# Unit, norm and projection as one pipeline, with the parts of the target rows made by VectorE in its loop

## What was changed

The first two blocks become one. Within the unit's loop GpSimd computes 1 / sqrt(variance + 1e-5) of each quad by a power and one step of refinement, and clears most of `sums`; TensorE projects the result before it is normalised (the rows of the projection's weight have their mean taken out beforehand, so the node mean drops out), ScalarE scales the projection by that root and casts the first part, and VectorE normalises the quad of three rounds ago and makes the other two parts of the quad of four rounds ago. The second turn of the normalised features is gone. The target list is turned, four blocks at a time, in rounds 3 to 6. Stores of rows and parts and the first loads of the edge loop are issued from this block. x is turned two rounds ahead where it was one, with one PSUM bank for each kind of transpose where there were two. In the edge loop's preparation VectorE makes two small constants first, clears less of `sums`, and ScalarE starts on the constants alone; ScalarE's scaling of the nodes moves from ahead of the loop to behind it.

```diff
                     pe.wait_ge(weights_in, 64)
                     pe.wait_ge(select_done, 1)
-                    for i in range(8):
+                    for i in (0, 2, 3, 4, 5, 6, 7, 1):
+                        if i == 1:
+                            pe.wait_ge(centred, 3)
                         pe.transpose(w_ps[:, i, :], raw[:, i, :], ident[:]).then_inc(w_turned, 1)
                     pe.wait_ge(heads_done, 2)
...
                     dve.memset(ext[:], 0.0).then_inc(ext_done, 1)
+                    dve.wait_ge(weights_in, 64)
+                    dve.tensor_reduce(far[:, 0:1], raw[:, 1, :], AX.X, ALU.add).then_inc(centred, 1)
+                    dve.wait_ge(centred, 1)
+                    dve.tensor_scalar(far[:, 0:1], far[:, 0:1], -1.0 / D, None, ALU.mult).then_inc(centred, 1)
+                    dve.wait_ge(centred, 2)
+                    dve.tensor_scalar(raw[:, 1, :], raw[:, 1, :], far[:, 0:1], None, ALU.add).then_inc(centred, 1)
                     whole_tile = 16 * (1 + (br > 0))
                     dst_w = tiles_i[0:ROWS, 1, :, :]
...
+                    sp.dma_start(dst_f[:], dst_rows).then_inc(d_in, 16)
+                    col, at_edge = column(sp, 0), edges_at(sp, 0)
+                    load_first(sp, 0)
+                    for h in range(2):
+                        load_idx(sp, h, at_edge)
+                    for n in range(NQ):
+                        sp.wait_ge(normed, QUAD * n + QUAD)
+                        sp.dma_start(rows_q[:, tiles_of(n), D:2 * D], nodes[:, tiles_of(n), :]).then_inc(rows_out, 16)
+                        sp.wait_ge(p_copied, n + 1)
+                        sp.dma_start(rows_q[:, tiles_of(n), 0:D], proj[:, tiles_of(n), :]).then_inc(rows_out, 16)
+                        if n >= 2:
+                            sp.wait_ge(cut, 3 * (n - 1))
+                            sp.dma_start(parts_q[:, tiles_of(n - 2), :, :], split[:, tiles_of(n - 2), :, :]
+                                         ).then_inc(parts_out, 16)
+                        if n == TURN_AT + ROUNDS_D - 2:
+                            sp.wait_ge(d_copied, copied_by(ROUNDS_D - 1))
+                            sp.dma_start(dst_row[:, 0:full_b * P * P].rearrange("o (b p e) -> p (o b) e", p=P, e=P),
+                                         d_row[:, 0:full_b, :]).then_inc(d_out, 16)
+                            sp.dma_start(dst_row[:, full_b * P * P:full_b * P * P + last_m * P]
+                                         .rearrange("o (p e) -> (o p) e", e=P), d_row[0:last_m, full_b, :]
+                                         ).then_inc(d_out, 16)
+                        if n == NQ - 4:
+                            sp.wait_ge(d_out, 32)
+                            for h in range(2):
+                                load_dst(sp, h, col)
+                    for n in (NQ - 2, NQ - 1):
+                        sp.wait_ge(cut, 3 * (n + 1))
+                        sp.dma_start(parts_q[:, tiles_of(n), :, :], split[:, tiles_of(n), :, :]).then_inc(parts_out, 16)
 
                 @block.gpsimd
                 def _(pool):
+                    def root(n):
+                        pool.wait_ge(aggr_done, QUAD * n + QUAD)
+                        if n:
+                            pool.wait_ge(rooted0, 6 * n)
+                        pool.tensor_scalar(v_s[:], moments[:, tiles_of(n), 1], LN_EPS, None, ALU.add).then_inc(rooted0, 1)
+                        pool.wait_ge(rooted0, 6 * n + 1)
+                        pool.tensor_tensor(g_s[:], v_s[:], half[:], ALU.pow).then_inc(rooted0, 1)
+                        pool.wait_ge(rooted0, 6 * n + 2)
+                        pool.tensor_tensor(s_s[:], g_s[:], g_s[:], ALU.mult).then_inc(rooted0, 1)
+                        pool.wait_ge(rooted0, 6 * n + 3)
+                        pool.tensor_tensor(s_s[:], s_s[:], v_s[:], ALU.mult).then_inc(rooted0, 1)
+                        pool.wait_ge(rooted0, 6 * n + 4)
+                        pool.tensor_scalar(s_s[:], s_s[:], -0.5, 1.5, ALU.mult, ALU.add).then_inc(rooted0, 1)
+                        pool.wait_ge(rooted0, 6 * n + 5)
+                        pool.tensor_tensor(rstd[:, tiles_of(n)], g_s[:], s_s[:], ALU.mult).then_inc(rooted0, 1)
+
                     pool.memset(nodes[:, ft:NTL, :], 0.0).then_inc(nodes_set, 1)
+                    pool.memset(half[:], -0.5).then_inc(nodes_set, 1)
+                    pool.wait_ge(nodes_set, 2)
+                    for n in range(NQ):
+                        root(n)
+                        if n < CLEARED:
+                            pool.memset(sums[:, cols_of(n)], 0.0)
 
                 @block.tensor
...
+                    def project(q):
+                        if q >= 2:
+                            pe.wait_ge(p_copied, q - 1)
+                        for i in range(QUAD):
+                            tile = q * QUAD + i
+                            mm = pe.matmul(p_ps[:, q % 2, i, :], work[:, tile * NODES:(tile + 1) * NODES], wT[:, 1, :],
+                                           start=True, stop=True)
+                        mm.then_inc(p_done, 1)
+
+                    def turn_dst(j):
+                        pe.wait_ge(d_in, 16)
+                        pe.wait_ge(y_copied, TURN_AT + j - 1)
+                        for b, m in turned_in(j):
+                            t = pe.transpose(turn_ps[0:m, b % 4 * P:(b % 4 + 1) * P], dst_f[:, b * P:b * P + m], ident[:])
+                        t.then_inc(d_turned, 1)
...
                         pe.matmul(r_ps[:, 0:QN], wT[:, 5, :], work[:, cols], start=True, stop=False)
                         pe.matmul(r_ps[:, 0:QN], wT[:, 2, :], sums[:, cols], start=False, stop=True).then_inc(gates, 1)
+                        if q == 0:
+                            turn_x(1)
+                        if 0 <= q - TURN_AT < ROUNDS_D:
+                            turn_dst(q - TURN_AT)
                         if q:
                             pe.wait_ge(pre_done, 2 * q)
...
-                        if q + 1 < NQ:
-                            turn_x(q + 1)
+                        if q + 2 < NQ:
+                            turn_x(q + 2)
                         if q:
                             turn_y(q - 1)
+                            project(q - 1)
                     turn_y(NQ - 1)
+                    project(NQ - 1)
 
...
+                    def scale_p(n):
+                        act.wait_ge(p_done, n + 1)
+                        act.wait_ge(rooted0, 6 * n + 6)
+                        for i in range(QUAD):
+                            t = n * QUAD + i
+                            m = act.activation(proj[:, t, :], p_ps[:, n % 2, i, :], ACT.Copy, scale=rstd[:, t:t + 1])
+                        m.then_inc(p_copied, 1)
+                        act.wait_ge(p_copied, n + 1)
+                        act.copy(split[:, tiles_of(n), 0, :], proj[:, tiles_of(n), :]).then_inc(cast_done, 1)
...
+                        if q == 0:
+                            copy_x(1)
+                        if q >= 3:
+                            scale_p(q - 3)
...
+                    def normalise(n):
+                        dve.wait_ge(rooted0, 6 * n + 6)
+                        dve.wait_ge(aggr_done, QUAD * n + QUAD)
+                        for t in range(n * QUAD, (n + 1) * QUAD):
+                            dve.tensor_scalar(nodes[:, t, :], nodes[:, t, :], moments[:, t, 0:1], rstd[:, t:t + 1],
+                                              ALU.subtract, ALU.mult).then_inc(normed, 1)
+
+                    def copy_dst(j):
+                        dve.wait_ge(d_turned, j + 1)
+                        for b, m in turned_in(j):
+                            if m < P:
+                                dve.tensor_copy(d_row[0:m, b, :], turn_ps[0:m, b % 4 * P:(b % 4 + 1) * P]
+                                                ).then_inc(d_copied, 1)
+                        b0, n = 4 * j, sum(m == P for b, m in turned_in(j))
+                        if n:
+                            dve.tensor_copy(d_row[:, b0:b0 + n, :],
+                                            turn_ps[:, 0:n * P].rearrange("p (b e) -> p b e", e=P)).then_inc(d_copied, 1)
+
+                    def cut_parts(n):
+                        b, pr, three = n % 2, proj[:, tiles_of(n), :], split[:, tiles_of(n), :, :]
+                        done = 3 * n
+                        dve.wait_ge(cast_done, n + 1)
+                        dve.tensor_tensor(rest[:, b, :, :], pr, three[:, :, 0, :], ALU.subtract).then_inc(cut, 1)
+                        dve.wait_ge(cut, done + 1)
+                        dve.tensor_copy(three[:, :, 1, :], rest[:, b, :, :]).then_inc(cut, 1)
+                        dve.wait_ge(cut, done + 2)
+                        dve.tensor_tensor(three[:, :, 2, :], rest[:, b, :, :], three[:, :, 1, :], ALU.subtract
+                                          ).then_inc(cut, 1)
+
                     for q in range(NQ):
                         cols = cols_of(q)
...
```

(104 more changed lines are left out.)

182 lines of the change are left out of this document (23 added, 159 removed).

## The computation

```python
# layer 0: messages, their sums by target, a gated recurrent unit
msg = (h[src] @ W_msg.T + b_msg) + edge_embed[edge_type]
messages = segment_sum(msg, dst)
h_new = gru_cell(messages, h, W_ih, W_hh, b_ih, b_hh)
x = layernorm(x + h_new)
# layer 1: gated edges
proj = x @ fc_weight.T
el, er = proj[src], proj[dst]
e = sum(leaky_relu(el + er, 0.2) * attn); gate = sigmoid(sum(el * er))
w = sigmoid(e * gate)
neigh = segment_sum(x[src] * w, dst) / max(deg, 1)
x = layernorm(x + (1 + eps) * x + neigh)
```

## Where the time went without the edit

| | us |
|---|---|
| median of the timed runs | 3044.38 |
| the profiled execution | 3048.35 |
| its span in the trace | 3046.3 |
| VectorE busy in the span | 2718.5 (89%) |
| GpSimd busy | 2030.5 (67%) |
| TensorE matmuls busy | 2018.9 (66%) |
| ScalarE busy | 1647.9 (54%) |

### Profiler output for the unedited kernel

The page is one execution under the profiler, slowest core; times in us unless marked ns, Lnnn a source line. Parts: engine busy times, 40 slices in busy tenths (PEclk is TensorE's granted clock), DMA queues, the critical chain, the costliest instruction groups (busy, mean ns, idle before and its releaser), DMA issues. The chain is left out here.

```text
span 3046.3 us, 64331 instructions
## 1 busy us (share of the span) xinstructions
PE 2018.9 (66%) x14041; PEld 1740.4 (57%) x14041; DVE 2718.5 (89%) x13434; ACT 1647.9 (54%) x3659; POOL 2030.5 (67%) x2105
## 2 busy tenths in 40 slices
PE   6999999998835555555555555555555655555555
PEld 3888888886434455545454555455454545454545
DVE  7998998995787899999999999999999999999995
ACT  4877777774435455444455444455454445444443
POOL 2476777774016777777777777777777777777760
PEclk9999999999976766676676776667767676767665
DMA  8233333333054444444444444444444444444441
GB/s 205 61 99 93 97 98 97 100 92 105 1 173 137 142 134 138 137 135 134 142 134 135 140 135 133 137 139 135 141 134 135 136 140 135 138 137 134 134 134 43
DMA packets 240643, 376.79 MB, mean 124 GB/s; under 512 B 107638, under 2 KB 156968, under 8 KB 239880
## 3 DMA queue, kind: packets, MB, share of 16 engines
q0 software_dynamic: 99600, 272.13, 30.4%
q1 hardware_dynamic: 138688, 102.35, 12.0%
q10 hardware_dynamic: 2212, 0.60, 0.1%
HBM read 350.21 MB, written 24.20 MB: 123 GB/s over the span
## 5 line engine op out<-in xcount | busy, mean ns | idle before, releaser
L1550 POOL DMA_INDIRECT got<-rows,idx x1624 | 1552.5, 956 | 545.1 <-issue 495.0
L1751 PE MATMUL sum_ps<-whot,got 128*128 128x128 f32 x3264 | 704.1, 387 | 523.7 <-DVE whot L1562 423.5
L1751 PEld LDWEIGHTS sum_ps<-whot,got 128*128 128x128 f32 x3264 | 607.4, 278 | 602.1 <-DVE whot L1562 475.0
L1744 PE MATMUL er_ps<-win,hot_t 128*128 128x128 bf16 x4932 | 513.5, 280 | 390.9 <-ACT hot_t L1692 357.0
L1744 PEld LDWEIGHTS er_ps<-win,hot_t 128*128 128x128 bf16 x4932 | 459.4, 132 | 440.1 <-ACT hot_t L1692 392.8
L830 POOL DMA_INDIRECT got<-y_rows,idx x448 | 456.6, 1019 | 201.1 <-issue 131.8
L1562 DVE TENSOR_SCALAR whot<-iota_f,dl,w_s 128x128 f32<-128x128 f32 x1632 | 458.1, 361 | 144.0 <-ACT w_s L1697 143.9
L988 ACT CAST cols<-c_ps 128x318 fp32r<-128x318 f32 x1176 | 493.0, 440 | 145.9 <-PE c_ps L1074 106.9
L1020 PE MATMUL span_ps<-y_parts,cols 128*126 128x256 f32 x2968 | 569.2, 320 | 0.3 <-ACT cols L988 0.2
L1688 ACT ACTIVATE apart<-dst_b,less 128x512 bf16<-128x512 int16 x406 | 290.0, 714 | 323.2 <-DMA dst_b<-dst_row 317.0
L1020 PEld LDWEIGHTS span_ps<-y_parts,cols 128*126 128x126 f32 x2968 | 454.4, 193 | 5.5 <-issue 0.7
(11 more groups left out here) (249 smaller groups left out, 1928.4 us busy)
## 6 DMA issues: line engine op xcount, KB each, us to landing
dst_b<-dst_row SPq DMA_DIRECT2D x59, 512.0 KB
got<-rows,idx POOLq DMA_INDIRECT x1624
dst_b<-dst_row SPq DMA_DIRECT2D x59, 384.0 KB
win<-parts SPq DMA_DIRECT2D x118, 96.0 KB
got<-y_rows,idx POOLq DMA_INDIRECT x448
parts<-split SPq DMA_DIRECT2D x13, 384.0 KB, 6.6
y_rows<-y_parts SPq DMA_DIRECT2D x1, 3584.0 KB, 9.9
rows<-nodes SPq DMA_DIRECT2D x13, 256.0 KB, 2.5
```

What stands on the lines that cost most here:

```text
L1550: pool.indirect_dma_start(got[:, c, i, :], None, rows, bass.IndirectOffsetOnAxis(ap=idx1[:, c, i:i + 1], axis=0)).then_inc(gathered[c], 16)
L1744: mm = pe.matmul(er_ps[:, c, i * D:(i + 1) * D], hot_t[:, c, i * P:(i + 1) * P], win[:, int(c >= HALF), part, :], start=(part == 0), stop= ...
L1751: mm = pe.matmul(sum_ps[:, 0:P], got[:, c, i, D:2 * D], whot[:, c, i, :], start=(c == 0 and i == 0), stop=(c == NS - 1 and i == STEP - 1))
```

## A guess before measuring

GpSimd's gathers were taken to pace the edge loop, so their start and unbroken running count: 23 us earlier start plus 18 us of wait less 1 us centring gives 40 us, hence 3004 us, range 2990 to 3022.

## Measured

Faster: a run takes 1.5% less time than it did.

The changed kernel took 2998.64 us (median of 4 runs, 2994.74 to 3001.01) beside 3044.0 us for the kernel before: a ratio of 0.985, with a 95% interval of 0.9833 to 0.9867. Measured again in another series, it took 2997.79 us beside 3048.72 us (0.9834, 0.9821 to 0.9848). So the change gains 45 to 51 us.

The account below looks back on a forecast made before the run.

Parts of the forecast that it names:

- the earlier start: Before the edge loop: unit and projection end near 874 us instead of 894, first gather about 23 us earlier.
- the wait: Start of the edge loop: GpSimd's 18.0 us wait for TensorE, read as a full ring of buffers, mostly goes.
- What had made the loop start late: Edge loop's preparation: VectorE's clearing ends near 888 us, before the ring is full; the parts are already stored.
- The fused unit and norm: Unit's loop: normalising and cuts move to VectorE, which becomes the bound at about 8.5 us a quad, some 12 us more.
- the target rows: Unit's loop: turning the target list there adds 2 to 3 us.
- The tail behind the loop: After the unit's loop: norms, statistics and cuts take about 14 us.
- The handover: Unit's end to first gather: about 3 us instead of 6, as indices and targets are loaded and parts stored.
- The centring of the weight: Kernel's start: taking the mean out of the projection's weight costs under 1 us.
- The scaling behind the loop: After the edge loop: the moved scaling of the nodes should hide beside the degree matmuls.
- The way to be slower: Unit's loop: GpSimd's six small operations and memset at 15 us a quad pace it, about 3067 us; slower had chance 0.04.
- The 151 us: Unit and norm before the change: time of both stages, set against 13 x 15 = 195 us in the slower case.

## Looking back

### Why the prediction was right

I forecast 3004 us, 2990 to 3022, and 2998.64 was measured. The mechanism held: an earlier first gather and no long wait behind it. The closeness is in part luck, since the earlier start was put too low by 9 us and the wait too high by 4, and the work of the gathers, which no step of the change touches, happened to be 4.3 us less in the trace of the changed kernel.

- **The main cause.** The edge loop is a chain of 1624 gathers issued by GpSimd, so the kernel ends earlier by as much as the first gather starts earlier and by the waits taken out of the chain. The first gather moved from 900.50 to 868.45 us; 30.2 us of that lie between the start of the unit's block and the first gather (159.8 us before, 129.6 after). And 14.1 us of long waits at the chain's start went. Over thirteen traces the stretch from the first gather to the products behind the loop, less the gathers' work and long waits, is 514.0 to 516.0 us: ordinary gaps of 0.30 us and an end of 18.8 to 20.1 us. So nothing else in the loop changed.
- **The wait for a buffer.** The gathers fill a ring of 7 buffers of 4, and GpSimd waits where a buffer is not yet read. I took 18 us for this wait, from a row of waits for TensorE that also holds short gaps; it was 14.1. That it came from the late start of the edge loop held: with the stores of the parts put back behind the unit, in the changed kernel, GpSimd waited 10.5 us again, and the kernel took 3009.2 us instead of 2998.6.
- **What had made the loop start late.** The prediction left this at VectorE's clearing and the parts' stores. In the kernel before two causes stood side by side. With the parts stored early in it the time was 1.0004 of before, with ScalarE's scaling of the nodes moved behind the loop 1.0004, with both 0.9978, and the waits were 10.7, 14.1 and 3.3 us. In the changed kernel the scaling's move is not what takes the wait away: put back ahead of the loop it brought no long wait. In the changed kernel ScalarE makes its first masks (it compares the list of targets with the nodes of the window) much earlier, so that the scaling is done in time behind them: they end 7.9 us after the first gather, where they ended 22.5 us after it.
- **The fused unit and norm.** The forecast had VectorE at about 8.5 us a quad once the pipe is full, which made 12 us more for the loop, and 2 to 3 for the target rows. VectorE is the bound as forecast, as giving its cuts (the making of the second and third part) to GpSimd shows: 7.13 us a round instead of 8.02. But the loop grew by 5 us and not by 14 to 15: from VectorE's first operation on the first quad to the start of its last combining operation it was 97.7 us instead of 92.5. A full round takes 8.02 us, 0.7 and not 1.2 more than before. I had summed the durations of a round's operations, and these overlap a little in the timeline: the rows of one full round add up to 8.3 us. And the first two rounds, with nothing to normalise or cut yet, are shorter than before, 5.7 and 6.7 us against 7.3: TensorE waits 0.7 us for the turned x over all rounds where it waited 13.0. The tail behind the loop was 15.6 us, forecast as 14.
- **The handover.** About 3 us were forecast from the last cut to the first gather; it was 4.3, and 6.3 before. With the parts no longer stored in the unit's block it was 2.4, so those stores cost 2 us there, which the forecast left out. With 1.9 us that the block started earlier for reasons not settled, the first gather came 32 us earlier, and not 23.
- **The small terms.** The centring of the weight costs nothing measurable: without it the kernel took 2997.14 us. The scaling behind the loop hides beside the degree products, and the tail from those to the end is 64.2 us in both kernels.
- **The way to be slower.** GpSimd's six small operations and its clearing take 4.0 us a quad (829.79 to 833.81 us in one round), not 15. That path was far off. The 151 us that it set against both stages before are 153.6 in the trace, which changes nothing.

VectorE or GpSimd for the parts is nearly a tie, for a reason that the prediction did not look at. On GpSimd the loop is 0.9 us a round faster, but in the tail its cuts delay the last roots and slow VectorE's normalising from 1.1 to between 2.4 and 4.2 us: the kernel took 2996.0 us. GpSimd for nine quads and VectorE for the last four took 2990.7 us, beside 2997.8 for the changed kernel on the same chip, with no overlap between the runs of the two.

### What to carry to other kernels

Find the engine whose chain of issues runs without a gap through the longest stage, and ask of any change ahead of it only two things: when does this chain start, and does it wait while its ring fills. Where a first ring waits, look for every late input of the consumer: a row shows the one that came last, and taking that one away gains little while another stands a few us behind it. Compare such moments by their distance from the chain's first issue, not by the clock of the trace, for the chain itself starts at another time in each run. And price the stores that are moved ahead: they can delay the start that they were to help. Give a helper engine work in a loop where it has room, and take it back in the tail, where it becomes the end of the chain.

### What the runs showed of the hardware that was not expected

- **VectorE's operations stretch beside GpSimd's.** A group of four normalising operations of VectorE, one tensor of 128 x 128 f32 each, took 1.11 us with GpSimd idle and 2.37, 3.33 and 4.17 us beside GpSimd's subtractions and casts. In the group of 4.17 us (in the kernel with all cuts on GpSimd) the four single operations of the trace, one row in the timeline, end at 856.75, 857.43, 858.67 and 859.78 us, each 0.08 us after the end of an operation of GpSimd beside it, which took 1.15 or 0.61 us. It goes the other way too: one of GpSimd's 128 x 4 operations took 0.64 us beside a subtraction of VectorE, and 0.19 without one. The Trainium skill, page "SBUF — State Buffer", section "SBUF: two separate sides", says that VectorE's operations in a 2-port mode or with two inputs in SBUF share a pair of ports with GpSimd as an exclusive lock, held by whichever starts first for the whole instruction. The ends at 0.08 us agree with that; that the normalising operation is of the kind that the page names, no run here shows.
- **A longer duration need not cost time.** With GpSimd's clearing beside them the same four operations were shown as 1.51 us and without it as 1.11, and the round was 8.02 us both times.
- **The gathers' work varies by execution.** The same 1624 gathers took 1548.2 and 1554.0 us of GpSimd in two executions of one program. That is as large as several of the effects tested here, so that waits and starts in the trace separated them and medians alone did not.
